# Default rows of the first layer: written by GpSimd, one piece at a time, in projection and attention

## What was changed

SyncE issues no copies of the default tile into xs_a any more. GpSimd issues them, each after the one before has landed: 8 of the 26 after its memsets in A, 18 after the x_res sums in B. The waits for them in G0 go away, as the barriers of A and B now stand between. The copies for the second layer (void1_st) stay where they were.

```diff
@@ -277,7 +277,7 @@
         gate_in = sem("gate_in")
         gate1_in = sem("gate1_in")
         shared_in = sem("shared_in")
-        void0_st = [sem(f"void0_st{s}") for s in range(2)]
+        void0_st = sem("void0_st")
         diag_zero = sem("diag_zero")
         front_free = sem("front_free")
         g_var = sem("g_var")
@@ -385,12 +385,6 @@
 
         halves = [h_x[:, NB - 1].rearrange("p j c -> p (j c)")[:, 0:CHOICES // 2 * D], s_b[:]]
 
-        def void_copies(g):
-
-            upto = [-(-tiles_of_groups(L0, n + 1) // VT) for n in range(g + 1)]
-            own = [upto[0]] + [b - a for a, b in zip(upto, upto[1:])]
-            return upto, sum(own[g % 2::2])
-
         def four_experts(eng, L, q):
 
             word = eng.value_load(tile_w[0:1, bass.ds(q, 1)], min_val=0, max_val=(1 << 4 * L.bits) - 1)
@@ -481,17 +475,8 @@
                 sp.wait_ge(pv_done, g)
                 v_load(g)
 
-            default_rows = {L.name: xs_d[L.name].rearrange("(n p r) c -> n p (r c)", p=P, r=VT) for L in (L0, L1)}
+            default_rows = xs_d["b"].rearrange("(n p r) c -> n p (r c)", p=P, r=VT)
             default_tiles = void_d[0:VT * P].rearrange("(p r) c -> p (r c)", p=P)
-
-            def voids_in(g):
-                upto, count = void_copies(g)
-                if g >= 2:
-                    sp.wait_ge(void0_st[g % 2], 16 * void_copies(g - 2)[1])
-                for i in range(upto[g - 1] if g else 0, upto[g]):
-                    sp.dma_start(default_rows["a"][i], default_tiles).then_inc(void0_st[g % 2], 16)
-
-            voids_in(0)
             end_stage(sp, "B")
 
 
@@ -510,11 +495,9 @@
             sp.dma_start(e_w2[:], sh2T.rearrange("(c p) n -> p c n", p=P)).then_inc(shared_in, 16)
             sp.dma_start(e_b[:], shb).then_inc(shared_in, 16)
             sp.dma_start(e_bs2[:], bs2.partition_broadcast(P)).then_inc(shared_in, 16)
-            voids_in(1)
             for g in range(2, NG):
                 sp.wait_ge(op_done, g - 1)
                 attended(g)
-                voids_in(g)
                 e = 4 * (g - 2)
                 if e < L0.E:
                     sp.dma_start(w_all0[:, e * L0.W:(e + 4) * L0.W].rearrange("p (e n) -> p e n", e=4),
@@ -573,7 +556,7 @@
                             sp.wait_ge(q["ix_ready"], m - nb + 1)
                         sp.dma_start(h_x[:, m % nb], rows[:, m * HB:(m + 1) * HB, :]).then_inc(q["x_in"][m % nb], 16)
                     if L is L0 and nb <= m < nb + L1.tiles // VT:
-                        sp.dma_start(default_rows["b"][m - nb], default_tiles).then_inc(void1_st, 16)
+                        sp.dma_start(default_rows[m - nb], default_tiles).then_inc(void1_st, 16)
                     for t in load_at.get(m, []):
                         token_in(t)
 
@@ -665,6 +648,16 @@
                 pool.memset(k_diag[s][:], 0.0)
             pool.memset(v_diag[:], 0.0)
             pool.drain().then_inc(diag_zero, 1)
+            default_rows = xs_d["a"].rearrange("(n p r) c -> n p (r c)", p=P, r=VT)
+            default_tiles = void_d[0:VT * P].rearrange("(p r) c -> p (r c)", p=P)
+
+            def voids_in(first, last):
+                for i in range(first, last):
+                    pool.dma_start(default_rows[i], default_tiles).then_inc(void0_st, 16)
+                    pool.wait_ge(void0_st, 16 * i + 16)
+
+            n_void = L0.tiles // VT
+            voids_in(0, n_void // 3)
             end_stage(pool, "A")
             pool.wait_ge(tanh_done, 1)
             pool.wait_ge(bo_in, 16)
@@ -673,6 +666,7 @@
             for t in range(0, NT, GT):
                 pool.tensor_tensor(x_res[:, t:t + GT, :], x_res[:, t:t + GT, :],
                                    bo_row[:].unsqueeze(1).to_broadcast([P, GT, D]), ALU.add)
+            voids_in(n_void // 3, n_void)
             end_stage(pool, "B")
 
             def numbers(L):
@@ -683,8 +677,6 @@
 
                 q = lay[L.name]
                 for g in range(NG):
-                    if L is L0:
-                        pool.wait_ge(void0_st[g % 2], 16 * void_copies(g)[1])
                     pool.wait_ge(g_slot, done[L.name] + g + 1)
                     for j in range(GT):
                         for k in range(L.K):
```

## The program it belongs to

```python
x = x + tanh(g_xattn[0]) * attention(layernorm(x), ctx)          # 16 heads
xn = layernorm(x)
probs = softmax(xn @ gate_w.T); _, idx = top_k(probs + gate_b, 6)
y = sum over experts e: cw[:, e] * ((silu(xn @ W1[e].T + B1[e]) * (xn @ W3[e].T + B3[e])) @ W2[e].T + B2[e])
x = x + tanh(g_ffn[0]) * (y + shared_expert(xn))
# second layer: a scan over time (wkv), then 64 experts, 8 for each token
```

## The kernel as it stood

| what | value |
|---|---|
| profiled execution, its own time | 2198.53 us |
| its span | 2196.6 us |
| xs_a<-h_x scatters (GpSimd, G0) | 192, busy 191.3 us, mean 997 ns, min 967 ns |
| xs_a<-void_d copies (SyncE) | 26 of 1128 KB, median 18.2 us from issue to landing, issued from 324.5 to 482.3 us |
| o_d<-oT stores (ScalarE, B) | 8 of 512 KB, median 3.9 us from issue to landing |
| qkv_d<-a_out stores (ScalarE, A) | 8 of 1536 KB, median 7.5 us |
| GpSimd idle before the bo_row product (waits in A) | 110.4 us, until 155.4 us |
| GpSimd busy with the x_res sums (B) | 156.4 to 181.7 us |
| GpSimd idle after them, until B ends | 166.8 us, until 348.5 us |

### Its profile

How to read it: one execution, slowest core, us unless ns; L and a number is a source line. 1 busy time by engine, 2 the same in 40 slices (tenths; PEclk the granted TensorE clock), 3 DMA queues, 4 the chain that set the end, 5 groups by cost and what they waited for, 6 DMA issues and landing times. The chain is left out here.

```text
span 2196.6 us, 36090 instructions
## 1 busy us (share of the span) xinstructions
PE 1713.8 (78%) x9338; PEld 1231.7 (56%) x9338; DVE 1318.7 (60%) x3675; ACT 708.2 (32%) x1956; POOL 1044.9 (48%) x1023
## 2 busy tenths in 40 slices
PE   1969994788819999999997665666207999999993
PEld 0437663555406777777775333333206998888872
DVE  5113333555515567777776688889703667777764
ACT  1422221222103333333332233333203555455441
POOL 5013000757763333434333027777774666666652
PEclk9989997899969999999998777677557999999996
DMA  4562439993346677787642217333664668888884
GB/s 152 183 160 67 99 94 307 364 332 132 110 145 227 225 269 274 264 294 272 219 164 89 97 46 265 126 134 117 237 240 148 195 197 287 283 273 289 278 272 172
DMA packets 243970, 444.64 MB, mean 202 GB/s; under 512 B 92432, under 2 KB 174480, under 8 KB 241040
## 3 DMA queue, kind: packets, MB, share of 16 engines
q1 hardware_dynamic: 169600, 267.49, 38.2%
q0 software_dynamic: 47376, 136.26, 16.9%
q10 hardware_dynamic: 26816, 38.80, 5.1%
HBM read 281.09 MB, written 237.60 MB: 236 GB/s over the span
## 5 line engine op out<-in xcount | busy, mean ns | idle before, releaser
L960 PE MATMUL ps<-w_all,h_xT 128*128 x2112 | 549.2, 383 | 0.0
L977 PE MATMUL ps<-w_all,h_hT 89*128 (+1 forms) x1472 | 416.6, 387 | 0.1
L708 POOL DMA_INDIRECT y_b<-h_y,h_ix x320 | 322.1, 1007 | 193.8 <-issue 125.5
L960 PEld LDWEIGHTS ps<-w_all,h_xT 128*128 128x128 f32 x2112 | 346.2, 192 | 46.4 <-issue 1.3
L708 POOL DMA_INDIRECT y_a<-h_y,h_ix x208 | 207.9, 999 | 345.0 <-DVE h_y L1723 336.3
L691 POOL DMA_INDIRECT xs_b<-h_x,slot_of x256 | 267.7, 1046 | 171.4 <-DVE slot_of L1574 94.0
L953 PE MATMUL ps<-ident,h_x 128*128 128x128 f32 x1056 | 205.7, 276 | 116.0 <-DMA h_x<-xs_b 72.3
L1723 DVE TENSOR_SCALAR h_y<-ps,h_sum 128x256 f32<-128x256 f32 x528 | 253.3, 480 | 33.9 <-issue 24.0
L977 PEld LDWEIGHTS ps<-w_all,h_hT 89*128 89x128 f32 (+1 forms) x1472 | 239.4, 191 | 29.2 <-issue 1.1
L953 PEld LDWEIGHTS ps<-ident,h_x 128*128 128x128 f32 x1056 | 148.7, 142 | 176.1 <-issue 113.6
L1198 ACT COPY h_xT<-ps 128x256 f32<-128x256 f32 x528 | 195.8, 371 | 146.1 <-PE ps L953 143.1
(11 more groups left out here) (240 smaller groups left out, 2245.7 us busy)
## 6 DMA issues: line engine op xcount, KB each, us to landing
xs_b<-void_d SPq DMA_DIRECT2D x40, 1128.0 KB
h_x<-xs_b SPq DMA_DIRECT2D x80, 564.0 KB
xs_a<-void_d SPq DMA_DIRECT2D x26, 1128.0 KB, 18.2
h_x<-xs_a SPq DMA_DIRECT2D x52, 564.0 KB, 4.1
h_c<-y_a ACTq DMA_DIRECT2D x28, 768.0 KB, 5.6
w_all<-in_exp SPq DMA_DIRECT2D x6, 2560.0 KB, 23.6
h_x<-y_b SPq DMA_DIRECT2D x28, 512.0 KB
s_b<-y_b SPq DMA_DIRECT2D x28, 512.0 KB
```

Of the source, the lines that this page charges most:

```text
L708: pool.indirect_dma_start(y_d[L.name], bass.IndirectOffsetOnAxis(ap=h_ix[:, s:s + 1], axis=0), h_y[:, s % YB, :], None).then_inc(q["y_st"] ...
L960: m = pe.matmul(ps[:, 2 + s % 2, 0:2 * L.H], h_xT[:, s % 2, c, :], w_all[:, bass.ds(e * L.W + c * 2 * L.H, 2 * L.H)], start=(c == 0), stop ...
L977: m = pe.matmul(ps[:, 6 + s % 2, 0:D], h_hT[0:w, s % 2, j, :], w_all[0:w, bass.ds(e * L.W + L.up0 + j * D, D)], start=(j == 0), stop=(j == ...
```

## Measured

Slower: a run takes 1.5% more time than it did.

| kernel | median | range | runs |
|---|---|---|---|
| before | 2199.02 us | 2196.15 to 2200.77 | 8 |
| changed | 2229.68 us | 2226.97 to 2236.51 | 7 |

The changed kernel is slower by 30.7 us: the ratio is 1.0148, with a 95% interval of 1.0133 to 1.0162. The profiled execution took 2236.89 us, just above the range of the others, so its span is 38.6 us above the span of before, more than the medians differ.

A forecast was written before the change was run, and what follows sets the result against it. The prediction took GpSimd's scatters and the slot numbers to bound the routing stage. It summed -3 us at attention's end, -1.5 in routing and +1 in projection and attention to about -3.5 us: 2195.5 us, range 2189 to 2203.

The forecast's parts named there:

- the price of the added traffic: Projection and attention: copies raise the DMA share and may delay projection stores and v loads; 1 us for both together.
- a few us of slack: Attention: the loads of v were said to have this much to spare beside the copies.
- bounded by the scatters and the slot numbers: Routing stage: GpSimd's scatters and the slot numbers set its length; no load delayed by copies ends a wait last.
- a gain of 0 to 3 us: Routing stage: taking 21 copies out gives this, the 3 from scatters averaging 997 ns against 967 at the least.
- Projection's stores: Projection: stores of 7.5 us may land late enough to hold a buffer as the DMA share nears 1.
- At the end of attention 3 us: End of attention: the last store took about 7 us beside five copies, against a median of 3.9; gain 3 us.
- A copy was estimated at 7 us: Projection and attention: each copy takes 7 us with issue and landing; eighteen end near 308, ahead of attention's end at 348.
- The strongest way to the other side: Attention: copies of 10 us or more end after 360, the barrier waits for GpSimd, loads queue; about 2212 us.

## Afterwards

### Why the prediction was wrong

The prediction forecast 2195.5 us, about 3.5 us faster; the kernel took 2229.68 us, 30.7 us slower.

The main cause: 18 copies from HBM to HBM were put beside attention, whose k, q and v loads share the 16 DMA engines with them, and each copy held up the issuing of those loads by some 3.5 us (an estimate, from 60.6 us of extra issuing beside them). In the trace SyncE's 24 loads of a group took 32.6 us to issue instead of 14.4, the groups followed each other every 28 to 37 us instead of 21.9 while the copies ran, TensorE waited 34.6 us for loads where it had waited for none, and attention ended 33.0 us later. With eight copies in the projection stage alone, and none beside attention, the kernel took 2196.88 us. With twelve long copies beside attention, out of 26, it took 2217.14 us; with the same twelve cut in packets a tenth as long on average 2206.42 us; and with the twelve long ones two at a time, behind each group's v loads, 2203.2 us. With 48 copies of 9 KB it took 2195.23 us, so it isn't GpSimd's activity.

The step that failed was the price of the added traffic. The prediction set 1 us for the projection and attention stages together. For projection it had a DMA share of 0.49 that would rise to nearly 1, for attention only that the v loads have "a few us of slack". Projection did cost that little: attention began 0.4 to 1.3 us later in the six kernels with eight long copies there. Attention cost 32.5 us net. Two things went wrong in that step.

- The price of a copy to the loads beside it was set without being worked out. The DMA share tells nothing of it: in projection it rose from 0.49 to 0.87 between 50 and 110 us and cost about 1 us, in attention from 0.40 to 0.78 and cost 32.5. A copy stands as 48 packets of some 24 KB on average, and a load is made of pieces of 256 B. The Trainium skill, page "DMA: Bandwidth & Descriptors", section "Queues, rings and completion order", says that each DMA engine goes round its queues and takes a whole packet from one before it turns to the next. If the packets that the trace counts are those, a load waits by the length of the other queue's packets. The two kernels with twelve copies in a row fit that, but do not prove it: 48 packets to a copy cost attention 24.6 us, 528 packets 9.7 us, but the short form also moved fewer bytes in a microsecond. No run here shows the taking of turns itself.
- The slack was given for the v loads alone and held against one landing. TensorE's new waits were 27.0 us for q and 7.6 for v. Loads do land later, in a median of 5.4 us instead of 2.7 for v between 187 and 300 us; but beside twelve short copies they landed as late, in 5.3 us, and attention lost only 9.7 us. What cost more is the issuing: 24 loads are issued one after the other on one queue, and the longest issue of a v load rose from 0.62 to 4.63 us, that of a q load from 1.81 to 5.43 (beside short copies 1.82 and 2.56). Eight v loads took 16.4 us to issue, 11.3 more than before. Of each group's 21.9 us SyncE needs about 14 to issue its loads, so some 8 us are to spare. With five or six copies to a group the issuing took 31 to 33 us, which is more than the whole group. Twelve long copies held it up by 39 us in all when they came in a row and by 37 us when they came two to a group, but attention lost 24.6 us in the one case and 8.2 in the other. The slack has to be held against the issuing of a whole group.

The other steps, one by one:

- The routing stage was said to be bounded by the scatters and the slot numbers and not by the copies that the trace named as releaser. That held: the first scatter waited 36.5 us without any copy, 35.8 before.
- From that stage a gain of 0 to 3 us was expected, by scatters that take less than 997 ns. There was none: the 192 scatters were busy 191.4 us after and 191.3 before, and the stage was 2.9 us longer in the profiled execution. In the kernel with eight copies moved it was 0.4 us longer.
- Projection's stores were said to land late. They did, in a median of 9.6 us instead of 7.5, and attention began 0.5 us later.
- At the end of attention 3 us were expected, since the last store would land without five copies beside it. That held: 3.9 us from issue to barrier instead of 7.1. It was lost in the 33.
- A copy was estimated at 7 us, and the eighteen to end near 308. They took 6.1 in the median and were issued by 293, so GpSimd ended no stage late.
- The strongest way to the other side was tied to copies of 10 us and more that make attention's barrier wait for GpSimd. The loss came with copies of 6 us and GpSimd idle for the last 88 us of the stage. That the loads would queue was named, but only as a companion of slow copies. In the kernel where all copies were cut short, they did take over 10 us and set the barrier, at 2232.56 us.

What stays open: a long copy held up SyncE's issuing by some 3.5 us and a short one by 2.3 (estimates, from the extra issuing time and the number of copies beside it). How much of that difference is the length of the packets, and how much the lower rate of a short copy (10 to 11 us instead of 6 to 7), is not shown. Nor is it shown whether long copies placed behind the v loads lose less for their place or only for coming two to a group. The 2.9 and 2.7 us by which the later stages were longer in the one profiled execution were not followed up.

### What to carry to other kernels

Before bulk transfers are moved into a stage whose DMA engines look half idle, look at what that stage loads and how: many small loads issued in series on one queue and needed every group can be held up far more than the DMA share tells, here by 2.0 us of the stage for a copy that lands in 6.1. Compare the time to issue one group's loads, plus the hold-up by the copies that fall in that group, with the time that the group takes. Put bulk copies into a stage whose own transfers are large and have slack (here projection, 1 us for eight copies), or let only so many run in each group as its slack bears (two here, behind the v loads); shorter pieces hurt less but last longer, and then the engine that issues them may end the stage last. When a wait is put down to a transfer, compare the time at which the wait ended with the time at which the other operand was written: the first scatter's wait was put down to a copy, but the scatter began within 1.0 us of the slot numbers being written, and the wait stayed when the copy was gone.

### What the runs showed of the hardware

- A contiguous copy of 1.155 MB from HBM to HBM stands as 48 packets in the records and lands in a median of 6.1 us when it is the only copy in flight; the same bytes walked row by row stand as 528 packets and take 10 to 11 us in the median.
- Loads beside long copies do not only land later (5.4 us instead of 2.7): SyncE's issue of a load of 64 KB, 0.3 to 0.6 us in the median, took up to 5.43 us. The hold-up shows in the issue rows, not in any engine's busy time.
- 48 copies of 9 KB, issued by GpSimd one at a time beside the same loads, lengthened attention by 0.3 us.
- Twelve copies of 1.155 MB held up the issuing of 120 loads of 64 KB by 39 us in a row and by 37 us two to a group; attention was 24.6 and 8.2 us longer.
